# c as one running sum, and the LSTM's input product at three places of the loop

**Profile.** One profiled execution on the slowest core, in us unless ns is written; L12 is line 12 of the kernel. 1 busy time (PEld: TensorE's weight loads), 2 busy tenths in 40 slices (PEclk: granted clock), 3 DMA queues, 4 the chain that ended last, 5 costly groups with the idle time before them and its releaser, 6 DMA issues.

```text
span 500.0 us, 86502 instructions
## 1 busy us (share of the span) xinstructions
PE 468.5 (94%) x39380; PEld 403.0 (81%) x39380; DVE 386.4 (77%) x3180; ACT 289.8 (58%) x1810; POOL 54.6 (11%) x261
## 2 busy tenths in 40 slices
PE   7489999999999999999999999999999999999997
PEld 3478888888788888888888888888888888888886
DVE  4248888878878888887887888788777888878776
ACT  3236666666556666666655666666665666566664
POOL 1001111111011111111101111101111111110100
PEclk9759999999999999999999999999999999999999
DMA  8200000000000000000000000000000000000000
GB/s 292 99 10 11 16 18 11 14 16 15 11 17 16 9 17 17 12 14 16 17 9 17 16 11 16 16 14 11 17 16 10 16 16 12 14 17 14 11 17 11
DMA packets 29324, 11.61 MB, mean 23 GB/s; under 512 B 28368, under 2 KB 28624, under 8 KB 28880
## 3 DMA queue, kind: packets, MB, share of 16 engines
q1 hardware_dynamic: 28824, 11.06, 8.3%
q10 hardware_dynamic: 440, 0.01, 0.1%
HBM read 6.86 MB, written 2.10 MB: 18 GB/s over the span
## 4 chain that ended last, share of the span: by engine, by line
PE 82%; DVE 8%; issue 4%; ACT 3%; DMA 3%; ACTq 0%; POOL 0%; SPq 0%; DVEq 0%
PE gate_acc L465 56%; PE rnn_acc L426 15%; PE x_acc L426 11%; ACT gates L248 3%; DVE terms L334 3%; DVE gate_acc L316 2%; DMA x_mm<-x 1%; DMA lstm_b<-lstm_b_dram 1%; DVE lstm_h L348 1%; DVE bank L339 1%; DVE rnn_turned L293 1%; ACT rnn_h L242 0%; ACT bank L257 0%; DVE gates L339 0%; POOL x L208 0%
## 5 line engine op out<-in xcount | busy, mean ns | idle before, releaser
L465 PEld LDWEIGHTS gate_acc<-lstm_h,lstm_wh 128*32 128x32 f32 x32768 | 310.9, 111 | 77.5 <-DVE lstm_h L348 65.6
L465 PE MATMUL gate_acc<-lstm_h,lstm_wh 128*32 128x8 f32 x32768 | 333.2, 179 | 23.7 <-DVE lstm_h L348 16.4
L334 DVE SCALAR_TENSOR_TENSOR terms<-gates 128x16 f32<-128x16 f32 x512 | 89.7, 175 | 77.7 <-ACT gates L248 71.3
L248 ACT ACTIVATE gates<-gate_acc 128x24 f32<-128x24 f32 x512 | 97.4, 190 | 65.7 <-PE gate_acc L465 12.8
L426 PE MATMUL rnn_acc<-rnn_wh,rnn_h 128*8 128x64 f32 (+3 forms) x4224 | 112.4, 224 | 3.2 <-ACT rnn_h L242 3.1
L239 ACT ACTIVATE rnn_h<-rnn_turned 128x16 f32<-128x16 f32 x256 | 55.3, 216 | 103.3 <-DVE rnn_turned L293 102.9
L316 DVE TENSOR_TENSOR gate_acc<-x_sums,lstm_b 128x48 f32<-128x48 f32 (+1 forms) x512 | 100.2, 196 | 2.4 <-ACT tanh_o L253 1.6
L208 POOL TENSOR_TENSOR x<-x_down,rnn_h 128x16 f32<-128x16 f32 x256 | 54.1, 221 | 428.1 <-DVE y_down L356 213.2
L339 DVE SCALAR_TENSOR_TENSOR bank<-terms 128x8 f32<-128x8 f32 x512 | 89.1, 174 | 8.9
L253 ACT ACTIVATE tanh_o<-gate_acc 128x8 f32<-128x8 f32 x512 | 89.5, 175 | 11.1 <-PE gate_acc L465 1.6
L257 ACT ACTIVATE bank<-bank 128x8 f32<-128x8 f32 x512 | 83.0, 162 | 17.1 <-DVE bank L339 1.7
(11 more groups left out here) (29 smaller groups left out, 31.6 us busy)
## 6 DMA issues: line engine op xcount, KB each, us to landing
x_mm<-x_dram SPq DMA_DIRECT2D x65, 32.0 KB, 1.7
x_mm<-x SPq DMA_DIRECT2D x64, 32.0 KB, 1.8
y_dram<-y_down SPq DMA_DIRECT2D x64, 32.0 KB, 1.5
x_down<-x_dram SPq DMA_DIRECT2D x1, 1888.0 KB, 7.8
lstm_wx<-lstm_wx_dram SPq DMA_DIRECT2D x1, 1024.0 KB, 6.4
lstm_wh<-lstm_wh_dram SPq DMA_DIRECT2D x1, 1024.0 KB, 8.3
rnn_wx<-rnn_wx_dram SPq DMA_DIRECT2D x1, 256.0 KB, 2.9
rnn_wh<-rnn_wh_dram SPq DMA_DIRECT2D x1, 256.0 KB, 3.1
```

The costliest lines, as they stand in the source:

```text
L248: nc.scalar.activation(gates[k][:, 0:IFG], gate_acc[:, IFG0 + k, 0:IFG * BATCH], TANH, scale=SUM_SCALE) \
L334: nc.vector.scalar_tensor_tensor(out=terms[k][:], in0=gates[k][:, 0:2], scalar=1.0, in1=gates[k][:, 2:4], op0=ALU.add, op1=ALU.mult).then_ ...
L465: last = nc.tensor.matmul(gate_acc[LANES * j:LANES * j + LANES, b, BATCH * i:BATCH * i + BATCH], lstm_wh[:, k, j, LANES * n:LANES * n + LA ...
```

**Starting point.**

| | value |
|---|---|
| Median of 3 runs | 500.68 us (500.17 to 503.41) |
| Profiled execution, its own time | 501.76 us |
| Span of its trace | 500.0 us |
| TensorE busy (PE, matmuls) | 468.5 us, 94% of the span |
| TensorE weight loads (PEld) | 403.0 us, 81% |
| VectorE (DVE) | 386.4 us, 77% |
| ScalarE (ACT) | 289.8 us, 58% |
| GpSimd (POOL) | 54.6 us, 11% |
| PE on the chain that ended last | 82% |
| Mean granted TensorE clock | 0.983 |

**Computes.**

```python
def step(prev_h, xw):                     # first layer: RNN
    next_h = jnp.tanh(prev_h @ Wh + xw)   # xw = x_t @ Wx + b
    return (next_h, next_h)

def step(carry, xz_t):                    # second layer: LSTM, c0 = 0
    prev_h, prev_c = carry
    z = xz_t + prev_h @ Wh                # xz_t = x1_t @ Wx + b, z is 8 x 1024
    ai, af, ao, ag = jnp.split(z, 4, axis=1)
    i = jax.nn.sigmoid(ai)
    f = jax.nn.sigmoid(af)
    o = jax.nn.sigmoid(ao)
    g = jnp.tanh(ag)
    next_c = f * prev_c + i * g
    next_h = o * jnp.tanh(next_c)
    return ((next_h, next_c), next_h)

x1 = x + rnn(x, cond, ...)                # x: 8 x 256 x 256, fp32; cond is h0 of both layers
y = x1 + lstm(x1, cond, ...)
```

**Change tried.**

- c: the input, forget and candidate gates used to lie in one PSUM bank for each half. Now the forget gates of both halves share one bank and get one Sigmoid; the input gate and the candidate of each half share another and get one Tanh. For each element of c, four terms stand in a row, with addends (0, tanh of i, 0, f times c) and factors (0, 1, candidate, 1). VectorE makes f times c for both halves in one `tensor_tensor`, and then c of each half with one `tensor_tensor_scan` over the 32 elements of 8 rows, state = (state + addend) x factor. c stays in fp32 in SBUF, and the second computation of c for the next step is gone.
- The order of TensorE's products in a step is new, and 14 of the 64 products (19 before) stand ahead of the wait for the second half of h.
- The LSTM's input product: its first half of the features comes in step 3 of the body, ahead of the first layer's step and of the branch; the second half is split in two by columns, in steps 0 and 1. The first layer's input product moves from step 0 to step 2.
- The first layer is 10 steps ahead in place of 8. `x1` has three places in its ring, and GpSimd copies `x1_mm` in place of a DMA.

```diff
--- before
+++ after
...
+RESET, ONE, INPUT, KEEP = range(4)
+TERMS = 4
...
-LEAD = 2 * PHASES
-EARLY = 7
+X1_RING = 3
+LEAD = 2 * PHASES + 2
+BIASED = 2 * PHASES
+NEXT_GROUP = 3
+EARLY = 2
...
+SPLIT_BLOCK = BLOCK_COUNT // 2
...
-        x1 = sbuf("x1", [128, RING, HALVES, LANES])
+        x1 = sbuf("x1", [128, X1_RING, HALVES, LANES])
...
-        gates = [sbuf(f"gates{k}", [128, IFG + 1, BATCH]) for k in range(HALVES)]
+        forget = sbuf("forget", [128, HALVES, BATCH])
+        rows = sbuf("rows", [128, HALVES, 2, BATCH, TERMS])
+        sums_c = sbuf("sums_c", [128, HALVES, BATCH, TERMS])
         tanh_o = sbuf("tanh_o", [128, HALVES, BATCH])
-        terms = [sbuf(f"terms{k}", [128, 2, BATCH]) for k in range(HALVES)]
...
-        banks = [psum(f"bank{k}") for k in range(HALVES)]
-        new_c = [banks[k][:, 0:BATCH] for k in range(HALVES)]
-        tanh_c = [banks[k][:, 64:64 + BATCH] for k in range(HALVES)]
+        new_c = [sums_c[:, k, :, TERMS - 1] for k in range(HALVES)]
+        tanh_c = [psum("tanh_c0")[:, 0:BATCH], sbuf("tanh_c1", [128, BATCH])[:]]
...
-        FIRST_X, NEXT_X = 2, 3 + RING
+        FIRST_X, NEXT_X = NEXT_GROUP, 2 * NEXT_GROUP
...
-            sp.dma_start(x_mm[:], x[:, RING]).then_inc(x_mm_loaded, 16)
+            sp.dma_start(x_mm[:], x[:, NEXT_GROUP]).then_inc(x_mm_loaded, 16)
...
-            def load_x1_mm(g):
-                sp.wait_ge(x_acc_ready, g)
-                sp.wait_ge(x1_ready, min((g + 1) * PHASES, T))
-                sp.dma_start(x1_mm[:], x1[:, g % RING]).then_inc(x1_mm_loaded, 16)
...
-                load_x1_mm(g + 1)
-                load_x_mm(g + RING + 1)
+                load_x_mm(g + NEXT_GROUP + 1)
...
-                if p == 0 and g == RING:
+                if p == 0 and g == X1_RING:
                     pool.wait_ge(x_acc_ready, 1)
-                if p == 0 and g > RING:
-                    pool.wait_ge(x1_mm_loaded, 16 * (g - RING))
-                if g >= RING:
-                    pool.wait_ge(y_ready, s - RING * PHASES + 1)
+                if g >= X1_RING:
...
-                nc.gpsimd.tensor_tensor(x1[:, ring(s), :, cols(p)], x_down[:, g, :, cols(p)],
+                nc.gpsimd.tensor_tensor(x1[:, x1_ring(s), :, cols(p)], x_down[:, g, :, cols(p)],
                                         rnn_h[:, (s + 1) % PHASES, :, cols(p + 1)], ALU.add).then_inc(x1_ready, 1)
+            def fill_x1_mm(g):
+                pool.wait_ge(x1_ready, min(g * PHASES + PHASES, T))
+                pool.wait_ge(x_acc_ready, g)
+                nc.gpsimd.tensor_copy(x1_mm[:], x1[:, g % X1_RING]).then_inc(x1_mm_ready, PHASES)
...
+                if s >= PHASES and s % PHASES == PHASES - 1:
+                    fill_x1_mm(s // PHASES)
+            for g in range(GROUPS, GROUPS + 2):
+                fill_x1_mm(g)
...
+            act.wait_ge(idle_zeroed, 1)
+            nc.scalar.activation(forget[:, 0], idle[:, 0:BATCH], SIGMOID)
...
-                if s >= LEAD:
+                if s >= BIASED:
                     nc.scalar.activation(rnn_h[:, (s + 1) % PHASES, :, cols(p + 1)], z, TANH).then_inc(rnn_h_ready, 1)
...
-            def gate_tanh(k, t):
-                act.wait_ge(gate_sums_ready[k], t + 1)
-                nc.scalar.activation(gates[k][:, 0:IFG], gate_acc[:, IFG0 + k, 0:IFG * BATCH], TANH, scale=SUM_SCALE) \
-                    .then_inc(gates_ready[k], 1)
+            def gate(bank):
+                return gate_acc[:, bank, 0:2 * BATCH].rearrange("q (n c) -> q n c", c=BATCH)
+            def forget_gate(t):
+                act.wait_ge(f_sums_ready, t + 1)
+                nc.scalar.activation(forget[:], gate(FORGET), SIGMOID, scale=2 * SUM_SCALE).then_inc(f_ready, 1)
+            def ig_tanh(k, t):
+                act.wait_ge(ig_sums_ready[k], t + 1)
+                nc.scalar.activation(rows[:, k, :, :, INPUT], gate(IG0 + k), TANH, scale=SUM_SCALE)                     .then_inc(ig_ready[k], 1)
...
-                gate_tanh(0, t)
-                gate_tanh(1, t)
+                forget_gate(t)
+                ig_tanh(0, t)
+                ig_tanh(1, t)
                 out_tanh(0, t)
                 c_tanh(0, t)
                 out_tanh(1, t).then_inc(o_ready, 1)
...
-            for k in range(HALVES):
-                nc.vector.memset(gates[k][:, IFG:], 0.0).then_inc(c_zeroed, 1)
+            nc.vector.memset(sums_c[:], 0.0).then_inc(c_zeroed, 1)
+            nc.vector.memset(rows[:, :, :, :, RESET], 0.0).then_inc(c_zeroed, 1)
+            nc.vector.memset(rows[:, :, :, :, ONE], 1.0).then_inc(c_zeroed, 1)
+            nc.vector.memset(rows[:, :, FACTORS, :, KEEP], 1.0).then_inc(c_zeroed, 1)
...
-            def put_ifg(t):
+            def put_f_ig0(t):
                 dve.wait_ge(x_sums_ready, t // PHASES * PHASES + PHASES)
-                put(slice(IFG0, IFG0 + HALVES), 0, IFG, t)
+                put(slice(FORGET, IG0 + 1), FIRST[FORGET], 2, t)
+            def put_ig1(t):
+                put(slice(IG1, IG1 + 1), FIRST[IG1], 2, t)
             def put_o(t):
                 dve.wait_ge(o_ready, t)
-                put(slice(OUT0, OUT0 + HALVES), IFG * HALVES, 1, t).then_inc(o_put, 1)
-            def make_terms(k, t):
-                dve.wait_ge(gates_ready[k], t + 1)
-                if t > 0:
-                    dve.wait_ge(c_kept[k], t)
-                nc.vector.scalar_tensor_tensor(out=terms[k][:], in0=gates[k][:, 0:2], scalar=1.0,
-                                               in1=gates[k][:, 2:4],
-                                               op0=ALU.add, op1=ALU.mult).then_inc(terms_ready[k], 1)
-            def update(k, out):
-                return nc.vector.scalar_tensor_tensor(out=out, in0=terms[k][:, 1], scalar=0.5,
-                                                      in1=terms[k][:, 0], op0=ALU.mult, op1=ALU.add)
+                put(slice(OUT0, OUT0 + HALVES), FIRST[OUT0], 1, t).then_inc(o_put, 1)
+            def make_fc(t):
+                dve.wait_ge(f_ready, t + 1)
+                for k in range(HALVES):
+                    dve.wait_ge(c_ready[k], t)
+                nc.vector.tensor_tensor(rows[:, :, ADDENDS, :, KEEP], forget[:], sums_c[:, :, :, TERMS - 1], ALU.mult) \
+                    .then_inc(fc_ready, 1)
             def make_c(k, t):
-                dve.wait_ge(terms_ready[k], t + 1)
-                update(k, new_c[k]).then_inc(c_ready[k], 1)
+                dve.wait_ge(ig_ready[k], t + 1)
+                if k == 0:
+                    dve.wait_ge(fc_ready, t + 1)
+                nc.vector.tensor_tensor_scan(sums_c[:, k].rearrange("q c n -> q (c n)"),
+                                             rows[:, k, ADDENDS].rearrange("q c n -> q (c n)"),
+                                             rows[:, k, FACTORS].rearrange("q c n -> q (c n)"), 0.0,
+                                             ALU.add, ALU.mult).then_inc(c_ready[k], 1)
...
                 nc.vector.scalar_tensor_tensor(out=y_down[:, r, :, cols(p)], in0=lstm_h[:, (t + 1) % RING], scalar=0.5,
-                                               in1=x1[:, r, :, cols(p)],
+                                               in1=x1[:, x1_ring(t), :, cols(p)],
                                                op0=ALU.mult, op1=ALU.add).then_inc(y_ready, 1)
...
-                if s == LEAD - 1:
+                if s == LEAD - 2:
                     turn_x_sums(0)
                     dve.wait_ge(bits_set, 1)
                     dve.wait_ge(lstm_b_scaled, len(GATE_RUNS))
-                    put_ifg(0)
+                    put_f_ig0(0)
+                    put_ig1(0)
                     put_o(0)
             for t in range(T):
-                if t % PHASES == PHASES - 1 and t + 1 < T:
+                if t % PHASES == PHASES - 1:
                     turn_x_sums(t // PHASES + 1)
-                make_terms(0, t)
+                make_fc(t)
                 make_c(0, t)
-                make_terms(1, t)
                 if t + 1 < T:
-                    put_ifg(t + 1)
+                    put_f_ig0(t + 1)
                 make_c(1, t)
+                if t + 1 < T:
+                    put_ig1(t + 1)
                 make_h(0, t)
                 if t + 1 < T:
                     put_o(t + 1)
                 make_h(1, t)
                 rnn_turn(t + LEAD)
-                for k in range(HALVES):
-                    update(k, gates[k][:, IFG]).then_inc(c_kept[k], 1)
                 if t % PHASES == PHASES - 1:
                     make_y(t - 1)
                 if group_x is not None:
                     if s > 0:
                         pe.wait_ge(rnn_z_turned, s_reg)
-                    if s >= LEAD:
+                    if s >= BIASED:
                         rnn_bias()
-                    rnn_input(group_x, start=s < LEAD)
...
-            def lstm_input(stationary, k):
-                return turned(x_acc, stationary[:, k], lambda j: lstm_wx[:, k, j], start=k == 0)
```

(97 more changed lines are left out.)

**Estimate beforehand.** The prediction took a 1.82 us ring through TensorE, ScalarE and VectorE as the bound, with TensorE nearly as full. 501 - 15 (loop) + 3 (prologue) = 489 us; it predicted 488, 8 times in 10 between 476 and 502.

**Effect.** New time over old: 1.0355, so slower.

The changed kernel takes 519.98 us (median of 4 runs, 518.7 to 520.29) against 502.05 us for the kernel before (4 runs, 500.17 to 503.48). The ratio is 1.0355, with a 95% interval of 1.0307 to 1.0402: slower by 3.6%, or 17.9 us. The time lies outside the predicted range of 476 to 502 us, and on the other side.

What follows compares the result with a forecast made beforehand.

Steps and rivals of the forecast that it cites:

- 15 us of gain: LSTM loop: 0.08 us saved in three of four steps, 3 x 64 x 0.08 = 15 us off.
- The step that failed: From terms to tanh of c: 0.41 us before; one scan over 32 elements would save about 0.16 us.
- ScalarE's order: On ScalarE, tanh of c stands behind the output gate of half 0, limiting the gain to 0.08 us a step.
- the forecast's 0.08 us: Output gate of half 0: needing 112 of TensorE's 128 instructions instead of 120, it moves by 0.08 us.
- The estimate of the scan's own length: VectorE's scan over 32 elements: 0.25 us with its gap, estimated from 0.17 us of an 8-element operation.
- the step ahead of the branch: Loop step given 0.43 us of input product: TensorE binds, its 0.25 us idle time is filled, nothing is won.
- The forecast's 3 us for the prologue: Ahead of the loop: two more first-layer steps at 1.32 us each, about 3 us with a further input product.
- The strongest way to the other side: Scan takes 0.4 us or more, or waits for forget product: 0.03 us more a step, 511 us; slower over 1%: 0.13.
- VectorE becomes the limit: In the loop, VectorE, already busy 77% of the span, would bind; about 0.03 us more a step, 511 us.

**Why the prediction was wrong.**

The ring is the chain of operations from the first product of a step to the h that starts the next step. Times within a step are medians, counted from its first product.

- **The main cause: both parts of the change cost, and they add up.** The new way to c (the scan, the gates' new banks and the new order of products) made the kernel 6.8 us slower by itself (ratio 1.0144). The new places of the input products with the longer lead and GpSimd's copy made it 11.2 us slower by themselves (1.0218). Together that is 18.0 us, and the whole change cost 17.9 (519.98 against 502.05 us). 15 us of gain had been forecast for the first part, and 3 us of cost for the second.
- **The step that failed: one scan in place of two operations was to save 0.16 us, and tanh of c, held only by ScalarE's order, was to start 0.08 us earlier in three steps of four.** tanh of c started 1.41 us after the step's start, before and after. The forecast let the scan start where `terms` had started, at 0.99 us, once the input and candidate gates were there. It started at 1.15, and the 0.16 us were gone. Of these, 0.07 are the gates themselves, whose tanh ended at 1.03 us instead of 0.96. The other 0.09 are the second input of the scan, the product of forget gate and c, which the forecast did not follow: its sums end at 0.56, the gate runs from 0.64 to 0.82, the product from 0.85 to 1.05, and the scan starts at 1.15.
- **The forget branch costs by its wait more than by its length.** The product ends only 0.02 us after the input gate. But 0.10 us pass from it to the scan, because the scan has two waits and the first is an instruction of its own. With the product put off into the scan of the next step, the scan followed the input gate by 0.03 us, at 1.05 to 1.10 us, a step with no input product of the LSTM took 1.80 us instead of 1.85, and the kernel took 504.09 us, against 509.28 with the new c alone. That run takes the product and its wait away together; the product with a single wait was not tried.
- **The output gate came 0.02 us earlier, not 0.08.** It needs 112 of TensorE's 128 instructions for a step instead of 120, as the forecast said, but in the new order the 128 take 0.045 us longer (the last starts at 1.152 us instead of 1.107). The gate's tanh started at 1.28 instead of 1.30. So even with nothing else in the way the forecast's 0.08 us were not there.
- **The rest of the ring grew as well.** The tanh of the input gate starts at 0.83 us, not 0.77. It needs one product more, but the last instruction that it needs starts only 0.02 us later (0.55 instead of 0.53). Why it comes 0.06 us later isn't shown; in most steps it starts 0.01 us behind the end of the forget gate on ScalarE. tanh of c takes 0.19 us, now from SBUF, instead of 0.16 from PSUM. So 0.025 us were added to each of 256 steps, where 0.08 were to go from three in four.
- **The estimate of the scan's own length was right** (0.25 us with its gap; the scan takes 0.22 to 0.23, and tanh of c starts 0.26 after it). With the forget product away tanh of c follows the start of the output gate by only 0.07 us, which agrees with the reading that ScalarE's order would be the next limit.
- **In the step ahead of the branch TensorE was to bind and nothing to be won: nothing was won, but it lost.** The forecast set 0.43 us of input product against 0.25 us of idle time in a ring of 1.82 us, without adding up the step. It is 1.15 + 0.14 + 0.43 + 0.23 = 1.95 us (the products of h, the gap behind them, the input product, the first layer's step), and the median is 1.947, against 1.832 before: 64 x 0.115 = 7.4 us. When one of the two waits ahead of the input product was taken out, 0.07 of the 0.14 us of gap went away.
- **GpSimd was left out of the sum.** Its copy of 0.24 us ran beside the c of the half that is on the ring. With the new placement alone that c took 0.22 us instead of 0.17, and step 2 took 1.867 us; with a DMA in place of the copy step 2 took 1.821, and the kernel 511.23 us instead of 513.6.
- **The forecast's 3 us for the prologue were nearly right for what they counted.** The two further first-layer steps took 2.36 us (1.32 each had been forecast) and the further input product 0.44. Yet step 12 starts 4.7 us later (53.8 against 49.1). What was left out are 0.84 us ahead of the fourth first-layer step, behind a slower load in this trace, and 1.3 us in the first passes of the loop.
- **The strongest way to the other side was named, with a time of 511 us and too small a chance.** A scan that waits for the forget product, and a ring longer by 0.03 us a step, is what happened in the ring (0.025; the new c alone took 509.28 us). The reason given with it, that VectorE becomes the limit, is not what happened: it was busy 381.4 us, less than the 386.4 before. And it left the cost of the new placement out, so that the measured 519.98 us lie beyond it.
- **Open:** with the new placement step 0, behind the branch, takes 1.862 us instead of 1.819, and still 1.846 with the DMA copy. TensorE's products are spaced wider at its start; what holds them there was not tried.

**What to carry to other kernels.**

When an operation is taken off a ring, follow every input of the one that replaces it back to the same start, let the last one set its time, and count the waits of the new operation: a branch that ends 0.02 us later can cost 0.09 if it brings a wait of its own. One that moves a factor into a branch of its own may only change which branch is last. When work is moved into another stage's idle time, add up the whole stage on that engine, gaps at the waits included, and compare the sum with the ring: here 0.43 us into 0.25 us of idle time cost 0.07 us a pass with the old order of products and 0.115 with the new one. And look at what runs beside the ring's operations on VectorE at that moment on GpSimd.

**What was not expected of the hardware.**

- VectorE's c was 0.05 us longer (0.17 to 0.22, and the scan 0.22 to 0.27) when GpSimd's copy of 128x64 ran beside it.
- tanh of 8 elements takes 0.162 us from PSUM to PSUM in the kernel before; after the change it takes 0.188 us from SBUF to PSUM (half 0) and 0.216 us from SBUF to SBUF (half 1). The Trainium skill, page "ScalarE: Activation LUTs", section "Step-by-step: what each stage is for", says that ScalarE writes to PSUM faster than to SBUF. The trace agrees, by 0.03 us between the halves, which took the same time while both wrote to PSUM. Nearly as much again came with the new input; it is in SBUF and also every fourth element now, and no run parts the two.
- The scan has two waits, and one of them is an instruction of its own. It stands between the forget product and the scan as DVEq (VectorE's sequencer) in the changed kernel's chain, and 0.10 us pass there, where 0.03 passed between `terms` and `bank` before (medians):

```profile
261.21 0.20 DVE rows L369
261.41 0.03 issue
261.44 0.02 DVEq L375
261.46 0.04 issue
261.50 0.23 DVE sums_c L376
```

- The same 64 products of a step (128 instructions), in another order over the banks, take 0.045 us longer on TensorE at the same granted clock of 1.00, which is the level of 2.4 GHz.
